# Where buffers start in SBUF: the small ones moved ahead of the large ones

## The chip, the cores and the metric

The kernel runs on one core of a Trainium2 chip. The metric is the device time of one execution, in microseconds (us). Before the change it is 549.29 us, the median of 3 runs (548.44 to 549.41).

## The reference

The input x has 4 sequences of 2048 positions with 512 channels, float32. A state-space layer runs over it forwards and backwards, each direction with parameters of its own; its output is added to x, and a layer norm follows. Then comes a product with a 512 x 512 matrix that is rounded to -1, 0 and 1 times a scale, a second residual addition and a second layer norm. Cut to what is computed:

```
def _s5(x, log_real, imag, B_real, B_imag, C_real, C_imag, D, log_Delta):
    Lam = complex(-exp(log_real), imag)             # 128 complex states
    Lambda_bar = exp(Lam * exp(log_Delta))
    B_bar = ((Lambda_bar - 1.0) / Lam)[:, None] * complex(B_real, B_imag)
    Bu = x @ B_bar.T                                # (4, 2048, 512) -> 128 states
    xs = associative_scan(x_t = Lambda_bar * x_(t-1) + Bu_t)
    return gelu(real(xs @ C_tilde.T) + D * x)       # back to 512 channels
x = layernorm(x + _s5(x, fwd) + flip(_s5(flip(x), bwd)))
scale = max(mean(abs(weight)), 1e-5)
x = layernorm(x + x @ (clip(round(weight / scale), -1, 1) * scale).T)
```

## The kernel before

All instructions of all engines are written out by hand, in Python loops over a plan that is made ahead of time, and each wait on a semaphore stands in the code. No scheduler decides the order. Every tile is a named SBUF tensor that `sb(name, shape)` (line 153) allocates: 128 partitions, and the shape after it, float32 or float32r, in each. The allocator gives out addresses within a partition in the order of the calls to `sb`, one after another, each rounded up to 32 bytes.

A sequence is cut into chunks of 512 positions (T). A step q of the plan visits a chunk in one direction: it computes the product with B (`u_products`, lines 376 to 418), rotates it by tables of sines and cosines so that the scan becomes real (`rotate_in`, VectorE), scans (`scan`, line 1048), rotates back (`rotate_out`), computes the product with C (`y_products`, lines 420 to 443), takes the gelu (ScalarE, line 656) and adds (GpSimd, line 900). When both directions of a chunk are done, four row blocks of it, two at a time (a "pair"), go through the transposes (line 462), the product with the ternary matrix (`feed_forward`, lines 465 to 481) and the second norm.

To keep float32 accuracy with float32r products, each operand is split in a high part, made on ScalarE, and a low part, made on GpSimd (x_hi and x_lo, st_hi and st_lo, s_hi and s_lo, bt_hi and bt_lo, ct_hi and ct_lo); each product is then made of three (for the ternary matrix, two) matmuls. A matmul has a moving operand, which streams 512 columns through the array, and weights of 128 columns, which are loaded ahead of it. For the three families of large matmuls these are:

| product | lines | moving operand | weights | matmuls in all |
|---|---|---|---|---|
| u (with B) | 403, 408, 413 | x_hi, x_lo | bt_hi, bt_lo | 624 |
| u, chunks 2 and 4 of the plan | the same | s_hi, s_lo, used as a second home of x | bt_hi, bt_lo | 96 |
| y (with C) | 433, 435, 441 | st_hi, st_lo | ct_hi, ct_lo | 768 |
| f (ternary matrix) | 474, 479 | wc | s_hi, s_lo | 512 |

The u matmuls alternate between two PSUM banks; the y matmuls write one bank twice or four times in a row, then another; the f matmuls write one bank eight times in a row. In the steady part TensorE does in each step: 8 transposes, 12 y, 16 f, 12 y and 24 u. The first chunk's u (line 397) is a float32 product of x_b with the raw B in g, and takes two instructions a matmul.

SyncE issues all DMAs: loads of x into x_a and x_b, weights into g, and the result out of res.

Of the kernel before, what the change touches and what calls it, by code (L numbers as in the profile page):

```python
# [6 lines left out]
P = 128  # L7
# [3 lines left out]
HB = H // P  # L11
# [18 lines left out]

Half = namedtuple("Half", "visit scan")


def plan():

    halves = []
    for b in range(NB):
        for i in range(NK):
            for d in (F_, B_):
                back, c = SCANS[d][i]  # L40
                halves.append(Half((b, ORDER[i], d), (b - back, c, d) if b >= back else None))
    return halves + [Half(None, s) for s in TAIL]


HALVES = plan()
NV = 2 * NB * NK
SCANNED = [h.scan for h in HALVES if h.scan]
NUMBER = {s: n for n, s in enumerate(SCANNED)}
AT = {s: q for q, s in enumerate(h.scan for h in HALVES) if s}


def live(q):
    return HALVES[q].visit is not None and HALVES[q].visit == HALVES[q].scan


def opens(s):

    b, c, d = s
    return NUMBER[s] < NUMBER[(b, c, 1 - d)]


def chunks_by_end():

    out, at = [], 0
    for s in SCANNED:
        if not opens(s):
            at = max(at + 2, AT[s] + 3)
            out.append((s[0], s[1], at))
    return out


FEEDS = chunks_by_end()
PAIRS = {}
for f_, (b_, c_, q_) in enumerate(FEEDS):
# [1 line left out]
    PAIRS[q_ + 1] = 2 * f_ + 1  # L76
END = max(PAIRS)
FEED_OF = {(b_, c_): f_ for f_, (b_, c_, _) in enumerate(FEEDS)}


def slots(spans, n):

# [5 lines left out]
        out[key], before[key] = i, who[i]  # L88
        held[i], who[i] = end, key
    return out, before  # L90

V_SLOT, V_BEFORE = slots([(HALVES[q].visit, q, AT[HALVES[q].visit]) for q in range(NV) if not live(q)], 4)
# [14 lines left out]
Y_AT[0], Y_AT[2] = 3, 6  # L109
Y_OF = {q: n for n, q in Y_AT.items()}  # L110


def feed_set(q):

    if q <= TAIL_AT:
        return 2
    if q < ALONE:
        return 0 if (q - TAIL_AT) % 2 else 2
    return (1, 0, 2)[(q - ALONE) % 3]


STEP_OF = {p: q for q, p in PAIRS.items()}
SET_BEFORE = {}
for p_ in sorted(STEP_OF):
    SET_BEFORE[p_] = max((o for o in range(p_) if feed_set(STEP_OF[o]) == feed_set(STEP_OF[p_])), default=None)


def feed_bank(pf, pu, pair, k):
    i = feed_set(STEP_OF[pair])
    return pf[:, k, :] if i == 2 else pu[:, i, k, :]  # L130


def scan_banks(q):

# [3 lines left out]
    d = HALVES[q].scan[2]  # L138
    return 1 - d if beside(q) else d


def beside(q):
    return LEAD <= q <= TAIL_AT and not live(q)


def build(nc, x_d, bt_d, ct_d, wt_d, d_d, par_d, out_d):
    f32, f32r = mybir.dt.float32, mybir.dt.float32r
# [4 lines left out]
    with ctx:  # L152
        def sb(name, shape, dt=f32):
            return ctx.enter_context(nc.sbuf_tensor(name, [P] + shape, dt))

        def sem(name):
            return ctx.enter_context(nc.semaphore(name))

        x_a = sb("x_a", [HB, T])
        x_b = sb("x_b", [2, HB, T])  # L160
        x_hi = sb("x_hi", [HB, T], f32r)
# [4 lines left out]
        ct_hi = sb("ct_hi", [4, H], f32r)  # L166
        ct_lo = sb("ct_lo", [4, H], f32r)
        wc = sb("wc", [HB, H], f32r)
        d_sb = sb("d_sb", [2, HB])
        tab = sb("tab", [2, 2, T])  # L170

        v = sb("v", [4, 2, T])
# [1 line left out]
        st = sb("st", [2, T])  # L174
        st_hi = sb("st_hi", [2, T], f32r)
        st_lo = sb("st_lo", [2, T], f32r)
        carry = sb("carry", [2, 2, 2])

        g = sb("g", [NG, HB, T])
        g2 = sb("g2", [2, 2, T])  # L180
# [2 lines left out]
        r = sb("r", [HB, W])  # L183
        square, copied = sb("square", [2, H]), sb("copied", [2, H])
        res = sb("res", [TB, H])

        square_sum, plain_sum, eps_term = sb("square_sum", [2]), sb("plain_sum", [2, 2]), sb("eps_term", [2, 2])
        stats = sb("stats", [2, 6])
        mv = sb("mv", [2, 2])
        stats_r, mv_r, r_var = sb("stats_r", [2, 6]), sb("mv_r", [2, 2]), sb("r_var", [2, 2])  # L190
        mean_term = sb("mean_term", [2])
        var_e = sb("var_e", [2])
        var = sb("var", [2])
        neg_mean = sb("neg_mean", [2])
        rstd = sb("rstd", [2])
        shift = sb("shift", [2])

        ident = sb("ident", [P])
        over_h = sb("over_h", [P])
        minus_half = sb("minus_half", [2])  # L200
        rho = sb("rho", [2])
        scale, inv_scale, eps_2 = sb("scale", [1]), sb("inv_scale", [1]), sb("eps_2", [1])

        pu = ctx.enter_context(nc.psum_tensor("pu", [P, 2, 2, T], f32))
        py = ctx.enter_context(nc.psum_tensor("py", [P, 2, T], f32))
# [41 lines left out]
        below = g[:, 4, :, :]  # L247
        ternary = res[:, :, :]
        ct_part = (res[:, :, :], g[:, 4, :, :])
        th_hi = sb("th_hi", [2], f32r)  # L250

        par = sb("par", [6])
        log_re_delta, lambda_im = par[:, 0:4], par[:, 4:6]
        exps = sb("exps", [4])
        minus_re, delta = exps[:, 0:2], exps[:, 2:4]
        e_const = sb("e_const", [4])
        pairs = sb("pairs", [13, 2])
        (exponent, theta, turns, th_lo, lam_re, lam_im, is_small, keep, modulus, temp, lr, li,
         first_cos) = (pairs[:, i, :] for i in range(13))
        first_phase = sb("first_phase", [2, 2])  # L260
        first_sin = sb("first_sin", [2])
        gain = sb("gain", [3, 2])
        abs_sum, half_scale = sb("abs_sum", [1]), sb("half_scale", [1])
# [929 lines left out]
                variance(PAIRS[q])  # L1193
            final(PAIRS[END], 1)


# [30 lines left out]
```

## Time and profile before

| what | value |
|---|---|
| median of 3 runs | 549.29 us |
| time of the profiled execution | 549.43 us |
| its span, first to last instruction | 547.6 us |
| TensorE matmul busy | 523.7 us, 96% |
| VectorE, GpSimd, ScalarE busy | 443.6, 444.1, 398.1 us |
| mean granted clock of TensorE | 0.996 |
| DMA | 68.62 MB, mean 125 GB/s |

TensorE's records overlap, since a matmul begins before the one ahead of it has left the array: a record of 0.39 us says little. What a matmul costs in a row of matmuls is the distance from its start to the next one's start, and that is read from the start column of a timeline, over a dozen matmuls or more. An engine named in the chain of waits is one whose work the end of the kernel hung on.

### The profile page before, as it was taken

The numbers are of one execution on the slowest core, as the hardware profiler recorded it, in microseconds if no ns is written. First come the engines' busy times: TensorE is split into PE (matmuls) and PEld (weight loads), VectorE is DVE, ScalarE is ACT, GpSimd is POOL, SyncE is SP. The second block draws the span as 40 slices with busy tenths as digits, with TensorE's granted clock in tenths as the row PEclk, the third lists the DMA queues.
The fourth block names the chain that finished last, engine by engine and source line by source line (L and its number), as shares of the span: only waits on it lengthen the run. The fifth ranks groups of instructions, "written<-read, shape, count | busy, mean of one in ns | idle before, by whom it ended". The sixth has DMA issues, their size and how long they took to land.

```text
span 547.6 us, 7110 instructions
## 1 busy us (share of the span) xinstructions
PE 523.7 (96%) x2340; PEld 416.9 (76%) x2340; DVE 443.6 (81%) x682; ACT 398.1 (73%) x636; POOL 444.1 (81%) x263
## 2 busy tenths in 40 slices
PE   9799999979999999999999999999999999899995
PEld 7387877767887888787887888877887887677783
DVE  8969998994888777998679678899679787797585
ACT  3755453677878778786977878787787878797872
POOL 7999675988879879697878969698796967699973
PEclk9989999999999999999999999999999999999999
DMA  7422233322534433253441434344341235331233
GB/s 279 181 79 77 78 113 116 127 104 78 192 117 154 153 115 117 95 175 116 153 155 48 183 111 160 117 154 149 126 156 51 96 116 192 116 116 39 78 116 116
DMA packets 19812, 68.62 MB, mean 125 GB/s; under 512 B 2368, under 2 KB 3392, under 8 KB 15680
## 3 DMA queue, kind: packets, MB, share of 16 engines
q1 hardware_dynamic: 19776, 68.17, 35.0%
q8 instruction: 19, 0.31, 0.2%
q14 instruction: 17, 0.14, 0.1%
HBM read 51.39 MB, written 16.78 MB: 124 GB/s over the span
## 4 chain that ended last, share of the span: by engine, by line
PE 67%; DVE 13%; POOL 9%; issue 5%; ACT 4%; POOLq 0%; DVEq 0%; ACTq 0%
PE py L441 8%; PE py L433 7%; PE pu L403 7%; PE py L435 7%; PE pu L413 7%; PE pu L408 7%; PE pf L479 7%; PE pf L474 6%; PE pf L461 3%; DVE pu L1068 3%; PE pu L397 3%; POOL rstd L880 2%; POOL st_lo L873 2%; POOL s_lo L887 2%; DVE stats L1098 2%
## 5 line engine op out<-in xcount | busy, mean ns | idle before, releaser
L433 PE MATMUL py<-st_hi,ct_hi 128*128 128x512 f32 x256 | 103.8, 405 | 4.3 <-ACT py L631 4.0
L435 PE MATMUL py<-st_hi,ct_lo 128*128 128x512 f32 x256 | 101.1, 395 | 0.0
L900 POOL TENSOR_TENSOR g<-g 128x1024 f32<-128x1024 f32 x32 | 77.8, 2435 | 22.0 <-ACT g L656 21.9
L656 ACT ACTIVATE g<-py 128x1024 f32<-128x1024 f32 x64 | 65.2, 1018 | 41.3 <-PE py L441 41.3
L900 POOL TENSOR_TENSOR g<-g,x_b 128x1024 f32<-128x1024 f32 x32 | 78.9, 2466 | 18.6 <-ACT g L656 18.6
L873 POOL TENSOR_TENSOR st_lo<-st,st_hi 128x1024 fp32r<-128x1024 f32 x32 | 78.3, 2448 | 15.8 <-ACT st_hi L602 15.8
L1038 DVE TENSOR_TENSOR prod<-pu,tab 128x1024 f32<-128x1024 f32 x32 | 39.2, 1224 | 63.0 <-PE pu L413 61.9
L887 POOL TENSOR_TENSOR s_lo<-g,s_hi 128x1024 fp32r<-128x1024 f32 x32 | 77.0, 2407 | 11.8 <-ACT s_hi L677 11.7
L631 ACT ACTIVATE py<-x_b,d_sb 128x512 f32<-128x512 f32 x124 | 80.8, 682 | 5.5
L441 PE MATMUL py<-st_lo,ct_hi 128*128 128x512 f32 x256 | 70.2, 396 | 2.6 <-POOL st_lo L873 2.6
L403 PE MATMUL pu<-x_hi,bt_hi 128*128 128x512 f32 x208 | 65.2, 395 | 3.6 <-issue 3.6
L602 ACT ACTIVATE st_hi<-st 128x1024 fp32r<-128x1024 f32 x32 | 33.9, 1058 | 46.9 <-PE py L441 46.9
L413 PE MATMUL pu<-x_lo,bt_hi 128*128 128x512 f32 x208 | 65.0, 394 | 0.0
L408 PE MATMUL pu<-x_hi,bt_lo 128*128 128x512 f32 x208 | 64.7, 392 | 0.0
L433 PEld LDWEIGHTS py<-st_hi,ct_hi 128*128 128x128 f32 x256 | 48.0, 188 | 18.0 <-issue 7.7
L441 PEld LDWEIGHTS py<-st_lo,ct_hi 128*128 128x128 f32 x256 | 47.8, 187 | 15.0 <-POOL st_lo L873 3.5
L479 PE MATMUL pf<-wc,s_lo 128*128 128x512 f32 x208 | 57.2, 396 | 1.5 <-POOL s_lo L887 1.3
L863 POOL TENSOR_TENSOR x_lo<-x_a,x_hi 128x1024 fp32r<-128x1024 f32 x24 | 57.7, 2410 | 0.0
L474 PE MATMUL pf<-wc,s_hi 128*128 128x512 f32 x208 | 56.9, 395 | 0.0
L435 PEld LDWEIGHTS py<-st_hi,ct_lo 128*128 128x128 f32 x256 | 48.1, 188 | 10.1
L403 PEld LDWEIGHTS pu<-x_hi,bt_hi 128*128 128x128 f32 x208 | 39.5, 191 | 12.7 <-issue 4.0
L880 POOL TENSOR_TENSOR rstd<-var,minus_half 128x2 f32<-128x2 f32 x32 | 29.0, 907 | 23.9 <-DVE var L1113 15.8
(147 smaller groups left out, 1084.9 us busy)
## 6 DMA issues: line engine op xcount, KB each, us to landing
x_b<-x_dram SPq DMA_DIRECT2D x29, 1024.0 KB, 4.9
out_dram<-res SPq DMA_DIRECT2D x64, 256.0 KB, 2.1
x_a<-x_dram SPq DMA_DIRECT2D x28, 512.0 KB, 3.7
x_b<-x_dram SPq DMA_DIRECT2D x4, 512.0 KB, 8.0
g<-bt_dram SPq DMA_DIRECT2D x2, 512.0 KB, 5.8
g<-ct_dram SPq DMA_DIRECT2D x1, 1024.0 KB, 8.9
g<-wt_dram SPq DMA_DIRECT2D x1, 1024.0 KB, 11.7
x_a<-x_dram SPq DMA_DIRECT2D x1, 1024.0 KB, 7.4
```

The source lines that it names most:

```text
L403: nc.tensor.matmul(pu[:, d, c, :], bt_hi[:, h, 2 * d + c, :], hi[:, h, :], start=(h == 0), stop=False)
L408: nc.tensor.matmul(pu[:, d, c, :], bt_lo[:, h, 2 * d + c, :], hi[:, h, :], start=False, stop=False)
L413: mm = nc.tensor.matmul(pu[:, d, c, :], bt_hi[:, h, 2 * d + c, :], lo[:, h, :], start=False, stop=(h == HB - 1))
L433: nc.tensor.matmul(py[:, k, :], ct_hi[:, 2 * d + c, P * h:P * h + P], st_hi[:, c, :], start=False, stop=False, skip_group_check=True)
L435: nc.tensor.matmul(py[:, k, :], ct_lo[:, 2 * d + c, P * h:P * h + P], st_hi[:, c, :], start=False, stop=False, skip_group_check=True)
L441: mm = nc.tensor.matmul(py[:, k, :], ct_hi[:, 2 * d + c, P * h:P * h + P], st_lo[:, c, :], start=False, stop=(c == 1), skip_group_check=True)
L474: nc.tensor.matmul(bank, s_hi[:, pair % 2, h, P * k:P * k + P], wc[:, h, :], start=False, stop=False, skip_group_check=True)
L479: mm = nc.tensor.matmul(bank, s_lo[:, pair % 2, h, P * k:P * k + P], wc[:, h, :], start=False, stop=(h == HB - 1), skip_group_check=True)
L631: nc.scalar.activation(py[:, k, :], xb_of(n)[:, h, :], ACT.Identity, scale=d_sb[:, d, h:h + 1]).then_inc(seeded, 1)
L873: nc.gpsimd.tensor_tensor(st_lo[:, :, :], st[:, :, :], st_hi[:, :, :].bitcast(f32), ALU.subtract).then_inc(st_lo_ready, 1)
L887: nc.gpsimd.tensor_tensor(s_lo[:, pair % 2, :, :], g[:, G_SLOT[FEEDS[f][0:2]], :, W * e:W * e + W], s_hi[:, pair % 2, :, :].bitcast(f32), ...
L900: nc.gpsimd.tensor_tensor(total, total, other, ALU.add).then_inc(added, 1)
```

## The change

The calls of `sb` are put in another order. Small tensors (up to 512 bytes in a partition) are allocated first, the large ones after them, in the order that they had among themselves; five small ones stay behind the large ones. No other line is changed: every engine has the same instructions in the same order with the same waits, and only the addresses in them differ.

Ahead of the first `sb` lie 16,384 bytes that the runtime reserves and four constants that take 128 bytes, so that the first tensor began at byte 16,512. The small tensors that now come first take it to 18,432, which is 9 x 2048. Each large tensor is a multiple of 2048 bytes long, so each of them starts at a multiple of 2048. The start of each tensor, as the remainder of its address by 2048:

| tensors | before | after |
|---|---|---|
| x_a, x_b, x_hi, x_lo, bt_hi, bt_lo, ct_hi, ct_lo, wc | 128 | 0 |
| tab, v, prod, st, st_hi, st_lo | 160 | 0 |
| g, g2, s_hi, s_lo, r, square, copied, res | 192 | 0 |
| d_sb 128, carry 160, square_sum 192, ... minus_half 1728, rho 1760, exps 1952, e_const 1984 | as named | the same |
| pairs | 2016 | 0 |

Blocks inside a large tensor lie at multiples of 512 bytes from its start, for weights too (128 columns of 4 bytes). The partition is filled up to byte 227,588 before and after.

```diff
@@ build
-        x_a = sb("x_a", [HB, T])
-        x_b = sb("x_b", [2, HB, T])
...
-        wc = sb("wc", [HB, H], f32r)
         d_sb = sb("d_sb", [2, HB])
-        tab = sb("tab", [2, 2, T])
...
-        st_lo = sb("st_lo", [2, T], f32r)
         carry = sb("carry", [2, 2, 2])
-        g = sb("g", [NG, HB, T])
...
-        res = sb("res", [TB, H])
         square_sum, plain_sum, eps_term = sb("square_sum", [2]), sb("plain_sum", [2, 2]), sb("eps_term", [2, 2])
...
         ident = sb("ident", [P])
         over_h = sb("over_h", [P])
...
+        th_hi = sb("th_hi", [2], f32r)
+        par = sb("par", [6])
+        exps = sb("exps", [4])
+        e_const = sb("e_const", [4])
+        first_phase = sb("first_phase", [2, 2])
+
+        x_a = sb("x_a", [HB, T])
+        x_b = sb("x_b", [2, HB, T])
+        x_hi = sb("x_hi", [HB, T], f32r)
+        x_lo = sb("x_lo", [HB, T], f32r)
...
+        wc = sb("wc", [HB, H], f32r)
+        tab = sb("tab", [2, 2, T])
+        v = sb("v", [4, 2, T])
...
+        g = sb("g", [NG, HB, T])
...
+        res = sb("res", [TB, H])
```

## Rows read from the trace of the kernel before

**Rows 1.** Page, part 1: busy us and share of the span of each engine, with instructions.

```profile
PE 523.7 (96%) x2340; PEld 416.9 (76%) x2340; DVE 443.6 (81%) x682; ACT 398.1 (73%) x636; POOL 444.1 (81%) x263
```

**Rows 2.** Page, part 4: the chain that ended last, by engine.

```profile
PE 67%; DVE 13%; POOL 9%; issue 5%; ACT 4%; POOLq 0%; DVEq 0%; ACTq 0%
```

**Rows 3.** Chain that ended last, by line; then pieces: start us, us, what.

```profile
by line: PE py L441 7.6%; PE py L433 7.3%; PE pu L403 7.2%; PE py L435 7.2%; PE pu L413 7.1%; PE pu L408 7.1%; PE pf L479 6.6%; PE pf L474 6.1%; issue 5.1%; PE pf L461 3.0%; DVE pu L1068 2.7%; PE pu L397 2.5%; POOL rstd L880 2.5%; POOL st_l
...
8.62 13.73 PE pu L397 x32
...
515.19 0.94 PE pu L474 x4
...
536.45 0.93 PE pu L479 x4
```

**Rows 4.** Timeline of PE, 335 to 364 us: start us, us, engine line.

```profile
335.04 0.40 PE L433 MATMUL py<-st_hi,ct_hi 128*128 128x512 f32 x1
...
337.84 0.63 PE L403 MATMUL pu<-x_hi,bt_hi 128*128 128x512 f32 x2
...
339.23 0.62 PE L403 MATMUL pu<-x_hi,bt_hi 128*128 128x512 f32 x2
...
342.85 0.62 PE L413 MATMUL pu<-x_lo,bt_hi 128*128 128x512 f32 x2
343.31 1.04 PE L461 MATMUL pf<-ident,r 128*128 128x128 f32 x8
...
346.98 1.09 PE L474 MATMUL pf<-wc,s_hi 128*128 128x512 f32 x4
...
350.71 0.40 PE L433 MATMUL py<-st_hi,ct_hi 128*128 128x512 f32 x1
...
353.51 0.63 PE L403 MATMUL pu<-x_hi,bt_hi 128*128 128x512 f32 x2
```

**Rows 5.** Timeline of PE, 33 to 66 us: moving operand changes from x_hi to s_hi.

```profile
36.15 0.61 PE L413 MATMUL pu<-x_lo,bt_hi 128*128 128x512 f32 x2
...
38.87 0.61 PE L413 MATMUL pu<-x_lo,bt_hi 128*128 128x512 f32 x2
39.32 0.63 PE L403 MATMUL pu<-s_hi,bt_hi 128*128 128x512 f32 x2
...
42.08 0.39 PE L433 MATMUL py<-st_hi,ct_hi 128*128 128x512 f32 x1
...
44.87 0.62 PE L403 MATMUL pu<-s_hi,bt_hi 128*128 128x512 f32 x2
...
47.61 0.40 PE L433 MATMUL py<-st_hi,ct_hi 128*128 128x512 f32 x1
```

**Rows 6.** Windows, 100 to 480 us: PE, PEld, DVE, ACT, POOL busy, PEclk, DMA share.

```profile
100.00:480.00 380.00, 369.87 (x1687) 299.08 (x1686) 307.34 (x431) 301.08 (x512) 311.92 (x163) 1.00 0.37 131
```

**Rows 7.** Chain from 144 to 224 us, pieces: start us, us, what.

```profile
153.12 1.23 DVE prod L1038
...
168.02 0.78 ACT res L702
168.94 1.06 PE pf L461 x8
...
216.30 1.23 DVE prod L1038
```

**Rows 8.** Groups of instructions on POOL by line and shape: busy us, mean ns.

```profile
L873 POOL TENSOR_TENSOR st_lo<-st,st_hi 128x1024 fp32r<-128x1024 f32 x32 | 78.3, 2448 | 15.8 <-ACT st_hi L602 15.8
...
L887 POOL TENSOR_TENSOR s_lo<-g,s_hi 128x1024 fp32r<-128x1024 f32 x32 | 77.0, 2407 | 11.8 <-ACT s_hi L677 11.7
L863 POOL TENSOR_TENSOR x_lo<-x_a,x_hi 128x1024 fp32r<-128x1024 f32 x24 | 57.7, 2410 | 0.0
```

**Rows 9.** Who waited for whom: us in total, times, longest us.

```profile
DVE prod L1038 <- PE pu L413: 61.9, 18, 6.4
...
PE pf L461 <- ACT res L702: 3.1, 7, 1.0
```

More of the change, by code:

```diff
@@ L157, in sem @@
             return ctx.enter_context(nc.semaphore(name))
-        x_a = sb("x_a", [HB, T])
-        x_b = sb("x_b", [2, HB, T])
-        x_hi = sb("x_hi", [HB, T], f32r)
-        x_lo = sb("x_lo", [HB, T], f32r)
-        bt_hi = sb("bt_hi", [HB, 4, P], f32r)
-        bt_lo = sb("bt_lo", [HB, 4, P], f32r)
-        ct_hi = sb("ct_hi", [4, H], f32r)
-        ct_lo = sb("ct_lo", [4, H], f32r)
-        wc = sb("wc", [HB, H], f32r)
-        d_sb = sb("d_sb", [2, HB])
-        tab = sb("tab", [2, 2, T])
-        v = sb("v", [4, 2, T])
-        prod = sb("prod", [2, T])
-        st = sb("st", [2, T])
-        st_hi = sb("st_hi", [2, T], f32r)
-        st_lo = sb("st_lo", [2, T], f32r)
-        carry = sb("carry", [2, 2, 2])
-        g = sb("g", [NG, HB, T])
-        g2 = sb("g2", [2, 2, T])
-        s_hi = sb("s_hi", [2, HB, W], f32r)
-        s_lo = sb("s_lo", [2, HB, W], f32r)
-        r = sb("r", [HB, W])
-        square, copied = sb("square", [2, H]), sb("copied", [2, H])
-        res = sb("res", [TB, H])
+        d_sb = sb("d_sb", [2, HB])
+        carry = sb("carry", [2, 2, 2])
         square_sum, plain_sum, eps_term = sb("square_sum", [2]), sb("plain_sum", [2, 2]), sb("eps_term", [2, 2])
@@ L202, in build @@
         scale, inv_scale, eps_2 = sb("scale", [1]), sb("inv_scale", [1]), sb("eps_2", [1])
+        th_hi = sb("th_hi", [2], f32r)
[7 more added lines that the diff above has]
+        x_lo = sb("x_lo", [HB, T], f32r)
+        bt_hi = sb("bt_hi", [HB, 4, P], f32r)
+        bt_lo = sb("bt_lo", [HB, 4, P], f32r)
+        ct_hi = sb("ct_hi", [4, H], f32r)
+        ct_lo = sb("ct_lo", [4, H], f32r)
+        wc = sb("wc", [HB, H], f32r)
+        tab = sb("tab", [2, 2, T])
+        v = sb("v", [4, 2, T])
+        prod = sb("prod", [2, T])
+        st = sb("st", [2, T])
+        st_hi = sb("st_hi", [2, T], f32r)
+        st_lo = sb("st_lo", [2, T], f32r)
+        g = sb("g", [NG, HB, T])
+        g2 = sb("g2", [2, 2, T])
+        s_hi = sb("s_hi", [2, HB, W], f32r)
+        s_lo = sb("s_lo", [2, HB, W], f32r)
+        r = sb("r", [HB, W])
+        square, copied = sb("square", [2, H]), sb("copied", [2, H])
+        res = sb("res", [TB, H])
         pu = ctx.enter_context(nc.psum_tensor("pu", [P, 2, 2, T], f32))
@@ L249, in build @@
         ct_part = (res[:, :, :], g[:, 4, :, :])
-        th_hi = sb("th_hi", [2], f32r)
-        par = sb("par", [6])
         log_re_delta, lambda_im = par[:, 0:4], par[:, 4:6]
-        exps = sb("exps", [4])
         minus_re, delta = exps[:, 0:2], exps[:, 2:4]
-        e_const = sb("e_const", [4])
         pairs = sb("pairs", [13, 2])
@@ L259, in build @@
          first_cos) = (pairs[:, i, :] for i in range(13))
-        first_phase = sb("first_phase", [2, 2])
         first_sin = sb("first_sin", [2])
```

## The prediction

> **What bounds the kernel now.** I read the busy times first, then the chain that ended last, then the timeline of TensorE, and the groups of the other engines last. TensorE is busy for 96% of the span, the others for 73 to 81% [rows 1]. In the chain it has 67%, VectorE 13%, GpSimd 9% [rows 2]. Between 100 and 480 us its granted clock is 1.00, the 2.4 GHz level [rows 6], so no time lies in the clock. The reader should see that TensorE works almost without a pause, and that what can shorten the kernel is the distance between matmuls, or the few stretches where another engine leads. Those have one form: VectorE begins a chunk at 153.12, and its steps and those of GpSimd and ScalarE behind them lead until TensorE's transposes start at 168.94; the next begins at 216.30 [rows 7]. Of the 63.2 us of such a round TensorE leads 47.4 us, three quarters.
>
> The timeline gives the distance between matmul starts, all with 512 columns. The last 16 of a row of u matmuls, 339.23 to 342.85, take 3.62 us, 226 ns each; the first six of the same row, from 337.84, take 1.39 us, 232 each; all 24, to 343.31, 227.9. Twelve y matmuls from 335.04 to 337.84 take 233.3 each, and another twelve from 350.71 to 353.51 the same; sixteen f matmuls from 346.98 to 350.71 take 233.1 [rows 4]. So y and f cost some 6 to 7 ns more than u, for the same columns, element type and clock.
>
> Why? They differ in three things: PSUM banks (u alternates), which operand repeats, and addresses. Two readings speak for addresses. First, u itself changes pace when only its moving operand is elsewhere: twelve u from 36.15 to 38.87 stream x_hi (remainder 128) at 226.7 ns; the twelve right behind them, with the same weights and banks, stream s_hi (remainder 192) from 39.32 to 42.08 at 230.0, and a later twelve, 44.87 to 47.61, at 228.3 [rows 5]. Second, y goes to the other bank after every four or two matmuls and f after every eight, and both keep 233, so a bank used twice in a row is an unlikely cause. With remainders the table of the change reads: u 128 moving and 128 weights, fast; u from s_hi 192 and 128, slower; y 160 and 128, and f 128 and 192, slowest. Where moving operand and weights start at the same remainder, matmuls are nearest to 213 ns, my estimate for 512 columns at one a cycle of 2.4 GHz.
>
> The Trainium skill says otherwise. Its page "SBUF — State Buffer", section "Who interferes with whom", gives TensorE two read ports of its own, one for the moving operand and one for weights, and says it never waits on anyone. By that rule, placement would not change the distances and the kernel would stay where it is, as in the second rival below. Rows 5 weigh against it here, since there the distance follows the operand.
>
> **The change, part by part.** No instruction is added, removed or moved, and no wait; only addresses differ. So there are four terms.
>
> *y and f.* Afterwards all four operands have remainder 0, the same for moving and weights, as u has now. I take them to u's mean over a row, with its slow start: about 227.5 ns in place of 233.2, so 5.7 ns each. On the chain y has 7.6 + 7.3 + 7.2 = 22.1% and f into pf 6.6 + 6.1 = 12.7% [rows 3], together 34.8% of 547.6, 190.6 us. The f matmuls of the tail that go into pu are listed apart, in 16 pieces of four matmuls from 515.19 to 536.45, 0.94 us each [rows 3], another 15 us. That is 206 us, or 883 matmuls of 233.2 ns, and 883 x 5.7 ns is 5.0 us. The 1280 y and f matmuls as a whole would save 7.3 us; the rest falls where VectorE leads, and becomes a wait of TensorE for the transposes' bank, today 3.1 us in 7 waits [rows 9]. Bounds: nothing (the distances stay) and 17.5 ns each (below, first rival).
>
> *u.* It is at equal remainders already. What may go is the slow start of its rows, since the y matmuls ahead then have the same pace. On the chain u has 7.2 + 7.1 + 7.1 = 21.4%, 117 us or 514 matmuls of 227.9; at 1 ns each that is 0.5 us. Bounds: from +2.8 us, if u falls to y's pace, to the loss of its whole excess over 213 ns.
>
> *GpSimd, ScalarE, VectorE.* The low part of the states (remainder 160) takes 2448 ns, those of the sums (192) 2407 and of x (128) 2410 [rows 8]. If the 40 ns are from its place, the few such instructions on the chain, inside GpSimd's 9%, win under 0.3 us; if all slow by as much, they lose as much. VectorE waits 61.9 us for u in any case [rows 9], so anything small on it is covered outside its own stretches. I take zero for all three.
>
> *DMA.* Its engines are 37% busy in the steady part [rows 6], and loads come ahead of use, so I take zero; cover gone would show as a wait of ScalarE for x.
>
> Sum: 549.43 (the profiled execution, 1.8 us of it outside the span, unchanged) minus 5.0 minus 0.5 is 543.9 us. The profiled execution is 0.1 us from the median of the runs, so the sum stands for that too. A count by rounds agrees: three TensorE-led steps of 40 y and f matmuls in each round of 63.2 us win 0.68 us, and with the stretch ahead of the first round and the tail behind the last this again comes to about 5 us.
>
> **Rivals.** *Better than u.* Remainder 128 may itself be costly, and 0 free. For it: rows of u begin at 232 and settle at 226, neither of which is 213. The float32 product of line 397 shows what no loss looks like: 32 instructions in 13.73 us [rows 3], 429 ns each, 2.4 over two passes of 213.3. Every matmul at 215.7 ns would save 17.5 x 883 + 12.2 x 514 ns, 21.7 us, giving 527.7; other engines are busy for 81% and would take some of that. Half of it is 538.6. Against it: that product reads at twice the time a column, which can hide a loss that stays. [...]
>
> *Nothing changes.* The pace follows the pattern of operands and banks, not their places, and only the 96 u matmuls from s_hi win 2 ns each, 0.2 us. For it: y and f differ from u in the pattern too, and both sit at the same 233 though their remainders differ. 549.2.
>
> *Slower.* Now every large buffer starts at the same remainder, so the moving operand, the weights of the next matmul and the buffers the other engines touch run through the same places at the same time. If such coincidence costs, u pays: 514 x 5.4 ns (227.9 to 233.3) is 2.8 us, y and f stay, 552.2 us. Against it: u has that coincidence today and is the fastest. It decides if u in the middle of a row needs over 230 ns.
>
> **How the numbers follow.** Forecast 0.52, better than u 0.10, nothing 0.26, slower 0.12. A measurement of this kernel tells 0.2%, 1.1 us, from no change. Faster: 0.52 + 0.10 + 0.02 from the third case, 0.64; same 0.25; slower 0.11. The forecast's own range is 542 to 546. The range has to reach no change, since that case holds a quarter: 550.0; below, to half of the best case: 538.5.
>
> **What would show it.** y and f at 226 to 229 ns from start to start in the middle of a row, the first six u of a row no slower than the rest, u from s_hi at the pace of u from x_hi, the round of 63.2 us shorter by about 0.7 us, and VectorE's stretch as long as before. Wrong if y and f stay at 233 (nothing), if all three fall well under 226 (better than u), or if the distances fall but the rounds don't, which would mean that another engine sets them.

## The result, and the profile after

The changed kernel takes 545.13 us, the median of 4 runs (544.06 to 545.44), against 549.35 us for the kernel before beside it (548.44 to 550.10). The ratio is 0.9913, 95% interval 0.9898 to 0.9927: 0.87% faster, between 4.0 and 5.6 us. The forecast was 543.9, with a range of 538.5 to 550.0. The profiled execution took 544.06 us, 5.4 less than the profiled one before, with a span of 542.2. It was the fastest of the four, at a mean granted clock of 0.994; the others had 0.988 to 0.991 and took 1.0 to 1.4 us longer.

Line numbers in the code are 13 lower than before (L403 is L390, L433 is L420, L474 is L461). First the page's busy times and its chain by engine, which answer to [rows 1, 2]:

```profile
PE 515.8 (95%) x2340; PEld 416.6 (77%) x2340; DVE 445.2 (82%) x682; ACT 398.3 (73%) x636; POOL 441.8 (81%) x263
...
PE 67%; DVE 13%; POOL 10%; issue 5%; ACT 4%; POOLq 0%; DVEq 0%; ACTq 0%
```

TensorE is busy for 7.9 us less with the same 2340 matmuls, its weight loads for as long as before (416.6 and 416.9 us), the other three engines for at most 2.3 us more or less, and the chain has the same shares to within one per cent of the span. Where TensorE's time went, its timeline shows, in the place that answers to [rows 4] (start us, us, line; a row of y begins at 331.79, of u at 334.51, the transposes at 339.96, f at 343.59, y again at 347.22):

```profile
331.79 0.39 PE L420 MATMUL py<-st_hi,ct_hi 128*128 128x512 f32 x1
...
334.51 0.61 PE L390 MATMUL pu<-x_hi,bt_hi 128*128 128x512 f32 x2
...
335.87 0.61 PE L390 MATMUL pu<-x_hi,bt_hi 128*128 128x512 f32 x2
...
339.96 1.03 PE L448 MATMUL pf<-ident,r 128*128 128x128 f32 x8
...
343.59 1.07 PE L461 MATMUL pf<-wc,s_hi 128*128 128x512 f32 x4
...
347.22 0.39 PE L420 MATMUL py<-st_hi,ct_hi 128*128 128x512 f32 x1
```

Twelve y take 2.72 us, 226.7 ns from start to start (before 233.3); 24 u take 5.45, 227.1 (227.9); the first six of them 1.36, 226.7 (232); sixteen f 3.63, 226.9 (233.1). All three families now run at one pace, which u alone had, and u's slow start is gone. Over all neighbouring starts in the trace, the first of a row left out, the means are 228.0 for y (before 233.1), 227.1 for f (233.1), 226.9 for u (228.1) and 227.0 for u from s_hi (228.9). At the 2.4 GHz level 226.7 ns is 544 cycles, for 512 columns.

The chain from 144 to 224 us, which answers to [rows 7]: VectorE's stretch from its start to the transposes, and the start of the next.

```profile
151.81 1.23 DVE prod L1025
...
167.63 1.07 PE pf L448 x8
...
214.22 1.23 DVE prod L1025
```

The stretch is as long as before, 167.63 - 151.81 = 15.82 us (168.94 - 153.12 = 15.82), and the round is 62.41 us in place of 63.18: 0.77 less, all of it where TensorE leads. Of the waits, those that moved (us, times, longest us), against [rows 9]:

```profile
DVE prod L1025 <- PE pu L400: 56.6, 16, 6.3
...
ACT st_hi L589 <- PE py L428: 28.9, 18, 3.5
ACT st_hi L589 <- DVE st L1075: 17.4, 9, 3.7
...
PE pf L448 <- ACT res L689: 4.9, 7, 1.2
```

The transposes now wait 4.9 us for the bank that ScalarE frees, in place of 3.1, and in nine steps the high part of the states waits for VectorE (before, all its listed waits were for y, 46.9 us in 27): with quicker matmuls other engines are late next. VectorE's own wait for u fell from 61.9 to 56.6 us.

GpSimd's low parts, against [rows 8] (columns as there):

```profile
L860 POOL TENSOR_TENSOR st_lo<-st,st_hi 128x1024 fp32r<-128x1024 f32 x32 | 77.4, 2418 | 16.2 <-ACT st_hi L589 16.2
L874 POOL TENSOR_TENSOR s_lo<-g,s_hi 128x1024 fp32r<-128x1024 f32 x32 | 76.8, 2401 | 11.8 <-ACT s_hi L664 11.7
L850 POOL TENSOR_TENSOR x_lo<-x_a,x_hi 128x1024 fp32r<-128x1024 f32 x24 | 57.8, 2413 | 0.0
```

The states' one went from 2448 to 2418 ns; the other two stay within 6 ns. More on this under the second and third run, and under the small differences.

### The profile page after: what moved, and what is told of

Same layout as the page of the kernel before. It is cut to its first block, busy times and chain, and to the rows that moved or that the text cites. A ratio compares the mean times of both kernels' runs of the same rounds, so it can differ in the third digit from the quotient of the medians.

```text
span 542.2 us, 7110 instructions
## 1 busy us (share of the span) xinstructions
PE 515.8 (95%) x2340; PEld 416.6 (77%) x2340; DVE 445.2 (82%) x682; ACT 398.3 (73%) x636; POOL 441.8 (81%) x263
## 4 chain that ended last, share of the span: by engine, by line
PE 67%; DVE 13%; POOL 10%; issue 5%; ACT 4%; POOLq 0%; DVEq 0%; ACTq 0%
PE py L428 7%; PE py L420 7%; PE pu L400 7%; PE pu L390 7%; PE pu L395 7%; PE py L422 7%; PE pf L466 6%; PE pf L461 6%; PE pf L448 3%; DVE pu L1055 3%; PE pu L384 3%; POOL rstd L867 3%; POOL st_lo L860 2%; POOL s_lo L874 2%; DVE stats L1085 2%
## 5 line engine op out<-in xcount | busy, mean ns | idle before, releaser
L420 PE MATMUL py<-st_hi,ct_hi 128*128 128x512 f32 x256 | 102.6, 401 | 4.6 <-ACT py L618 4.5
L422 PE MATMUL py<-st_hi,ct_lo 128*128 128x512 f32 x256 | 100.0, 391 | 0.0
L860 POOL TENSOR_TENSOR st_lo<-st,st_hi 128x1024 fp32r<-128x1024 f32 x32 | 77.4, 2418 | 16.2 <-ACT st_hi L589 16.2
L1025 DVE TENSOR_TENSOR prod<-pu,tab 128x1024 f32<-128x1024 f32 x32 | 39.2, 1224 | 57.9 <-PE pu L400 56.6
L874 POOL TENSOR_TENSOR s_lo<-g,s_hi 128x1024 fp32r<-128x1024 f32 x32 | 76.8, 2401 | 11.8 <-ACT s_hi L664 11.7
L428 PE MATMUL py<-st_lo,ct_hi 128*128 128x512 f32 x256 | 68.8, 390 | 2.7 <-POOL st_lo L860 2.7
L390 PE MATMUL pu<-x_hi,bt_hi 128*128 128x512 f32 x208 | 64.7, 392 | 3.7 <-issue 3.7
L420 PEld LDWEIGHTS py<-st_hi,ct_hi 128*128 128x128 f32 x256 | 48.1, 188 | 17.3 <-issue 7.1
L850 POOL TENSOR_TENSOR x_lo<-x_a,x_hi 128x1024 fp32r<-128x1024 f32 x24 | 57.8, 2413 | 0.0
L466 PE MATMUL pf<-wc,s_lo 128*128 128x512 f32 x208 | 56.0, 391 | 1.7 <-POOL s_lo L874 1.7
L461 PE MATMUL pf<-wc,s_hi 128*128 128x512 f32 x208 | 55.7, 389 | 0.0
L390 PEld LDWEIGHTS pu<-x_hi,bt_hi 128*128 128x128 f32 x208 | 39.3, 190 | 12.3 <-issue 4.1
```

Of the source, the lines that this page charges most:

```text
L390: nc.tensor.matmul(pu[:, d, c, :], bt_hi[:, h, 2 * d + c, :], hi[:, h, :], start=(h == 0), stop=False)
L420: nc.tensor.matmul(py[:, k, :], ct_hi[:, 2 * d + c, P * h:P * h + P], st_hi[:, c, :], start=False, stop=False, skip_group_check=True)
L422: nc.tensor.matmul(py[:, k, :], ct_lo[:, 2 * d + c, P * h:P * h + P], st_hi[:, c, :], start=False, stop=False, skip_group_check=True)
L428: mm = nc.tensor.matmul(py[:, k, :], ct_hi[:, 2 * d + c, P * h:P * h + P], st_lo[:, c, :], start=False, stop=(c == 1), skip_group_check=True)
L461: nc.tensor.matmul(bank, s_hi[:, pair % 2, h, P * k:P * k + P], wc[:, h, :], start=False, stop=False, skip_group_check=True)
L466: mm = nc.tensor.matmul(bank, s_lo[:, pair % 2, h, P * k:P * k + P], wc[:, h, :], start=False, stop=(h == HB - 1), skip_group_check=True)
```

## The experiments

Two theories of addresses were to be told apart: that the pace hangs on the *difference* between the starts of the moving operand and the weights, and that it hangs on each operand's *own boundary*. A third, that the pattern of operands or banks sets it, had fallen with the result, since pattern and banks are unchanged. All kernels are the changed kernel with starts moved by small pads; large buffers at another remainder were put behind the others, each group behind its pad. Each kernel was timed beside the kernel before, on the same chip.

**All at 32.**

```diff
+        sb("pad_32", [8])
         x_a = sb("x_a", [HB, T])
```

> All large buffers start at remainder 32 of 2048, so moving operand and weights are still at equal remainders, but none at a multiple of 64. If the pace hangs on the difference between the two starts: u, y and f all stay at 226.7 ns from start to start and the time at 545.1 us (544 to 546). If it hangs on each operand's own boundary: all three families go to 233 ns or more, u too, and the time to 549.4 plus 2.8 for u, 552 us (550 to 554).

Measured: 545.2 us, ratio to before 0.9908 (0.9891 to 0.9926), the same as the changed kernel. TensorE's timeline (y from 333.08, u from 335.80, transposes, f from 344.88, y from 348.51):

```profile
333.08 0.39 PE L418 MATMUL py<-st_hi,ct_hi 128*128 128x512 f32 x1
...
335.80 0.62 PE L388 MATMUL pu<-x_hi,bt_hi 128*128 128x512 f32 x2
...
341.24 1.04 PE L446 MATMUL pf<-ident,r 128*128 128x128 f32 x8
...
344.88 1.07 PE L459 MATMUL pf<-wc,s_hi 128*128 128x512 f32 x4
...
348.51 0.39 PE L418 MATMUL py<-st_hi,ct_hi 128*128 128x512 f32 x1
```

y takes 226.7 ns, u 226.7, f 226.9, though no operand starts at a multiple of 64. So multiples of 64 bytes or more are not what makes it faster, and neither are the multiples of 2 KB of the change; the difference of the starts, which is still zero, fits.

**Only the states at 32; only the sums at 64.**

```diff
+        sb("pad_32", [8])
+        st_hi = sb("st_hi", [2, T], f32r)
+        st_lo = sb("st_lo", [2, T], f32r)
```

> Only st_hi and st_lo, the moving operands of y, start at remainder 32; everything else at 0. Both theories of addresses: y back at 233.3 ns, f and u stay at 226.7; y has about 519 matmuls on the chain, 519 x 6.6 ns = 3.4 us, so 548.5 us (547.5 to 549.5). If a good part of the gain came from elsewhere than the matmuls' pace: under 547 us.

```diff
+        sb("pad_64", [16])
+        s_hi = sb("s_hi", [2, HB, W], f32r)
+        s_lo = sb("s_lo", [2, HB, W], f32r)
```

> Only s_hi and s_lo start at remainder 64: weights of f, and moving operand of the 96 u matmuls that use them. Difference of starts: f back at 233 ns, those 96 at 229, y and other u at 226.7; about 364 matmuls of f on the chain x 6.4 ns = 2.3 us, 547.4 us (546.5 to 548.3). Own boundary of 64 bytes: nothing changes, 545.1 us; own boundary of 128: as with the difference.

Measured: 548.91 us with the states at 32 (0.9979, 0.9968 to 0.9990) and 547.0 with the sums at 64 (0.9953, 0.9939 to 0.9968). In the first y is back at 233.3 ns, in the second f at 233.4, and the other of the two keeps 226.8 to 227.4 once its rows have run for eight matmuls. In the first kernel's timeline f runs from 347.13 to 350.78 and y from there to 353.58:

```profile
347.13 1.09 PE L459 MATMUL pf<-wc,s_hi 128*128 128x512 f32 x4
...
350.78 0.40 PE L418 MATMUL py<-st_hi,ct_hi 128*128 128x512 f32 x1
...
353.58 0.63 PE L388 MATMUL pu<-x_hi,bt_hi 128*128 128x512 f32 x2
```

Sixteen f in 3.65 us, 228.1 each; twelve y in 2.80, 233.3. Beside the kernel with all at 32, on the same chip, y alone is worth 3.7 us and f with the u from s_hi 1.8; together 5.5, and the whole gain there was 5.1. By the ratios it is 3.9 and 2.5 us, of 5.1; the intervals leave each of the two uncertain by about 1 us. As far as these runs can tell, the matmuls' pace is all of the gain. GpSimd, too, speaks against a part of its own: with the sums at 64, where the states and their parts all start at 0, its states' instruction is slow again:

```profile
L858 POOL TENSOR_TENSOR st_lo<-st,st_hi 128x1024 fp32r<-128x1024 f32 x32 | 78.4, 2449 | 15.6 <-ACT st_hi L587 15.6
```

2449 ns, as before the change; in the kernel with everything at 32 it took 2419. These 30 ns do not follow its buffers' place. The instruction took 2418 to 2426 ns in four kernels (the changed one, all at 32, the one with differences of 256, and the one with 64 and 32 weight columns) and 2448 to 2455 in the others; what the 30 ns hang on stays open.

**Differences of 128 bytes.**

```diff
+        sb("pad_128", [32])
+        bt_hi = sb("bt_hi", [HB, 4, P], f32r)
+        bt_lo = sb("bt_lo", [HB, 4, P], f32r)
+        st_hi = sb("st_hi", [2, T], f32r)
+        st_lo = sb("st_lo", [2, T], f32r)
+        s_hi = sb("s_hi", [2, HB, W], f32r)
+        s_lo = sb("s_lo", [2, HB, W], f32r)
```

> bt, st and s start at remainder 128, all else at 0: y streams at 128 with weights at 0, f and u stream at 0 with weights at 128, u from s_hi has both at 128. Difference of starts: y, f and most u at 229 ns or more (above 548 us), u from s_hi at 226.7. Own boundary (128 bytes or less): all at 226.7, 545.1 us. A third outcome, some pair under 226.7 ns, would say that equal starts are not the best that placement can do.

Measured: 552.05 us, ratio 1.0038 (1.0023 to 1.0053), slower than the kernel before. y from 337.43, u from 340.22, transposes, f from 349.48 to 353.21:

```profile
337.43 0.40 PE L418 MATMUL py<-st_hi,ct_hi 128*128 128x512 f32 x1
...
340.22 0.63 PE L388 MATMUL pu<-x_hi,bt_hi 128*128 128x512 f32 x2
...
345.82 1.03 PE L446 MATMUL pf<-ident,r 128*128 128x128 f32 x8
...
349.48 1.09 PE L459 MATMUL pf<-wc,s_hi 128*128 128x512 f32 x4
...
353.21 0.40 PE L418 MATMUL py<-st_hi,ct_hi 128*128 128x512 f32 x1
```

y takes 232.5, u 233.3, f 233.1 ns. Every operand is at a multiple of 128 and every family is slow; u, fast in both kernels, is slow for the first time. Together with the kernel with all at 32, this rules out the own boundary. The u from s_hi, with both at 128, has 227.7 late in its rows.

**Differences of 256 bytes, and u at +32.**

```diff
+        sb("pad_32", [8])
+        x_hi = sb("x_hi", [HB, T], f32r)
+        x_lo = sb("x_lo", [HB, T], f32r)
+        sb("pad_256", [56])
+        st_hi = sb("st_hi", [2, T], f32r)
...
+        s_lo = sb("s_lo", [2, HB, W], f32r)
```

> Starts: st and s at 256, x_hi and x_lo at 32, all else 0. So moving minus weights is +256 for y, -256 for f, +32 for u, +256 for the u from s_hi. If the pace hangs on that difference and only multiples of 512 are free: all three at 229 to 233.5 ns and the time 551 to 553 us. If it repeats every 256 bytes: y, f and u from s_hi at 226.7, u at 233, 545.1 + 514 x 6.6 ns = 548.5 us. If half a block of weights apart is best: y or f under 226.7 and the time under 545 with u's 3.4 us taken off.

Measured: 547.13 us, ratio 0.9958 (0.9941 to 0.9974). y from 335.01, u from 337.73, transposes, f from 346.98 to 350.61:

```profile
335.01 0.39 PE L419 MATMUL py<-st_hi,ct_hi 128*128 128x512 f32 x1
...
337.73 0.63 PE L389 MATMUL pu<-x_hi,bt_hi 128*128 128x512 f32 x2
...
343.33 1.03 PE L447 MATMUL pf<-ident,r 128*128 128x128 f32 x8
...
346.98 1.07 PE L460 MATMUL pf<-wc,s_hi 128*128 128x512 f32 x4
...
350.61 0.39 PE L419 MATMUL py<-st_hi,ct_hi 128*128 128x512 f32 x1
```

y 226.7 and f 226.9 at differences of +256 and -256, u 233.3 at +32. So starts 256 bytes apart do as well as equal ones. The slow u costs 0.45% against the changed kernel's ratio, 2.5 us; the two intervals leave 1.2 to 3.7 us, so the 3.4 that 514 x 6.6 ns makes is not refuted.

**Other signs, other sizes.** Three kernels, each with a difference of its own for each family.

```diff
+        sb("pad_32", [8])
+        ct_hi = sb("ct_hi", [4, H], f32r)
+        ct_lo = sb("ct_lo", [4, H], f32r)
+        sb("pad_64", [8])
+        x_hi = sb("x_hi", [HB, T], f32r)
+        x_lo = sb("x_lo", [HB, T], f32r)
+        wc = sb("wc", [HB, H], f32r)
```

> Starts: ct at 32, wc and x at 64, all else 0. Moving minus weights is -32 for y, +64 for f, +64 for u, 0 for the u from s_hi; so y and f have the difference of before with the other sign, and u has the +64 that the u from s_hi had (228.8 ns). If the sign doesn't matter: y 233.3, f 233.1. If only the family's pattern of operands decides how much a difference costs: u 229. If +64 is a cheap difference whatever the family: f 229 too. Time 549 to 552 us in all of these; under 548 only if a sign is free.

```diff
+        def shifted(name, k, n, form, **sizes):
+            whole = sb(name, [2 * n + 8], f32r)
+            return [whole[:, k + i * n:k + i * n + n].rearrange(form, **sizes) for i in range(2)]
+        st_hi, st_lo = shifted("st_split", 4, 2 * T, "p (c t) -> p c t", c=2)
+        bt_hi = sb("bt_hi", [HB, 4, P], f32r)
+        bt_lo = sb("bt_lo", [HB, 4, P], f32r)
+        x_hi, x_lo = shifted("x_split", 1, HB * T, "p (h t) -> p h t", h=HB)
+        wc = sb("wc", [HB, H], f32r)
+        s_hi, s_lo = shifted("s_split", 2, 2 * HB * W, "p (s h w) -> p s h w", s=2, h=HB)
```

> Small differences: moving minus weights is +16 bytes for y, +4 for u, -8 for f. If the difference counts to the byte, all three at 229 to 233.5 ns, 551 to 553 us. If only lines of 16 bytes count: u and f near 226.7, y slow, 548.5 us. If lines of 32 or more: all at 226.7 and 545.1 us.

```diff
+        sb("pad_96", [24])
+        st_hi = sb("st_hi", [2, T], f32r)
...
+        s_lo = sb("s_lo", [2, HB, W], f32r)
+        sb("pad_256", [40])
+        wc = sb("wc", [HB, H], f32r)
+        x_split = sb("x_split", [2 * HB * T + 16], f32r)
+        x_hi, x_lo = (x_split[:, 12 + i * HB * T:12 + (i + 1) * HB * T].rearrange("p (h t) -> p h t", h=HB)
+                      for i in range(2))
```

> Moving minus weights is +96 for y, +160 for f, +48 for u and +96 for the u from s_hi (starts: st and s 96, wc 256, x_hi and x_lo 304, all else 0). Of the differences run so far only multiples of 256 gave 226.7 ns, +64 gave 228.7, the others 230.7 to 236.5. If equal starts are the best there is: all of these at 228 or more, 549 to 552 us. If the two reads only have to keep out of each other's way, some difference should beat equal starts: a family under 226 ns, down to the 213 of one column a cycle, and the time under 547.

Measured: 548.72 us (ratio 0.9981, 0.9965 to 0.9997), 549.11 (0.9990, 0.9979 to 1.0001) and 552.03 (1.0034, 1.0014 to 1.0054). The times of the first two lie below what was expected, the last one's at the upper end. The table has the mean distance between starts, from the ninth matmul of a row on, by moving start minus weights start. The differences are given modulo 256, since 256 apart did as well as equal; for the others this period was not tested:

| difference | ns from start to start | where |
|---|---|---|
| 0 | 226.7 to 227.4 | u, y, f in the changed kernel, all at 32, and +-256 |
| +4 | 236.7 | u |
| +16 | 231.4 | y |
| +32 | 233.2 to 233.3 | y before and with the states at 32; u |
| +40 | 233.1 | u from s_hi |
| +48 | 230.2 | u |
| +64 | 228.2 to 228.8 | u from s_hi before and with the sums at 64; u; f |
| +96 | 233.1 | y, u from s_hi |
| 128 | 232.6 to 233.0 | y, u, f |
| +160 | 234.2 | f |
| -64 | 233.4 | f before and with the sums at 64 |
| -32 | 233.2 | y |
| -8 | 230.7 | f |

The family plays no part where two can be compared (+32, +64, +96, 128). The sign does: +64 costs 2 ns, -64 costs 6.7. Sixteen f at +64 show it, from 346.67 to the y at 350.33, 228.8 ns each (233.1 at -64, before the change):

```profile
346.67 1.08 PE L460 MATMUL pf<-wc,s_hi 128*128 128x512 f32 x4
...
350.33 0.40 PE L419 MATMUL py<-st_hi,ct_hi 128*128 128x512 f32 x1
```

Four bytes are enough, and cost most: 24 u at +4 run from 339.05 to the transposes at 344.73, 236.7 ns each.

```profile
339.05 0.64 PE L391 MATMUL pu<-x_split,bt_hi 128*128 128x512 f32 x2
...
344.73 1.04 PE L449 MATMUL pf<-ident,r 128*128 128x128 f32 x8
```

The same kernel, the one with shifts of a few bytes, shows something else. Its TensorE is busy for 527.1 us, 11.3 more than in the changed kernel, yet by the ratios it is only 4.2 us longer; with differences of 128, TensorE is busy for 10.5 us more and the kernel is 6.9 us longer. GpSimd got faster in it:

```profile
L875 POOL TENSOR_TENSOR s_split<-g,s_split 128x1024 fp32r<-128x1024 f32 x32 | 64.1, 2003 | 12.6 <-ACT s_split L665 12.6
L851 POOL TENSOR_TENSOR x_split<-x_a,x_split 128x1024 fp32r<-128x1024 f32 x24 | 48.1, 2007 | 0.0
```

The low parts of the sums and of x take 2003 and 2007 ns in place of 2401 and 2413 in the changed kernel, and GpSimd's share of the chain falls from 10% to 6%, which fits a kernel that is shorter than TensorE's part would make it; that nothing else helps there was not shown. Here their high and low parts start 8 and 4 bytes past a multiple of 32, while g and x_a start at one; in all other kernels these buffers start at multiples of 16. The states' low part, at +16, keeps 2455. Whether the start itself counts or its distance from g and x_a was not tested, and no run has this together with equal starts on TensorE.

No difference beats equal starts on TensorE; the last kernel's timeline shows the three that were tried for that (y from 337.04, u from 339.84, transposes, f from 349.04 to 352.78: 233.3, 230.0, 233.8 ns):

```profile
337.04 0.39 PE L420 MATMUL py<-st_hi,ct_hi 128*128 128x512 f32 x1
...
339.84 0.62 PE L390 MATMUL pu<-x_split,bt_hi 128*128 128x512 f32 x2
...
345.36 1.03 PE L448 MATMUL pf<-ident,r 128*128 128x128 f32 x8
...
349.04 1.10 PE L461 MATMUL pf<-wc,s_hi 128*128 128x512 f32 x4
...
352.78 0.39 PE L420 MATMUL py<-st_hi,ct_hi 128*128 128x512 f32 x1
```

**Which weights: the matmul's own, or the next one's?** While a matmul streams, the weights of the next are loaded: in the changed kernel a u matmul starts at 350.165 us, and the load for the next one begins at 350.168 and takes 188 ns.

```diff
+        sb("pad_32", [8])
+        bt_lo = sb("bt_lo", [HB, 4, P], f32r)
+        ct_lo = sb("ct_lo", [4, H], f32r)
```

> Only ct_lo and bt_lo, the low parts of the weights, start at 32. In y two of three matmuls keep equal starts with their own weights, in u the same; f is untouched at 226.7. If the matmul's own weights matter, the slow distances stand at line 435 and 408 (their numbers in the kernel before); if it is the next matmul's weights, loaded while this one streams, they stand one matmul earlier. Time: a third to a half of y and u slow by 6.6 ns, on the chain about 1030 matmuls: 545.1 + 2.3 to 3.4 = 547.4 to 548.5 us. If one odd operand spoils the whole row: up to 552 us.

Measured: 549.22 us (0.9986, 0.9974 to 0.9999), above the range for a third to a half of the matmuls and within the last case, a whole row spoiled: u at 232.0 and y at 231.2 late in their rows, spread over all lines (a u from L388 to L393, as they are numbered there, 235, the other steps of u 230 to 234). One odd operand in three slows the whole row, and which weights count can't be read from it. A cleaner order of operands was tried next:

```diff
+        sb("pad_128", [32])
+        s_lo = sb("s_lo", [2, HB, W], f32r)
```

> Only s_lo starts at 128; f runs four matmuls with s_hi (equal starts), four with s_lo (moving minus weights -128), and again. If what counts is the weights that a matmul uses: slow distances, 233 ns, are those that begin at the four matmuls with s_lo. If it is the weights loaded meanwhile for the next one: those that begin at the last matmul with s_hi and the first three with s_lo, and the last with s_lo is fast. f's mean 230 either way, time about 546.5 us.

Measured: 546.34 us, one run. Four matmuls each of s_hi, s_lo, s_hi, s_lo start at 314.15, 315.07, 316.00 and 316.92, and y at 317.86:

```profile
314.15 1.08 PE L459 MATMUL pf<-wc,s_hi 128*128 128x512 f32 x4
315.07 1.10 PE L464 MATMUL pf<-wc,s_lo 128*128 128x512 f32 x4
316.00 1.08 PE L459 MATMUL pf<-wc,s_hi 128*128 128x512 f32 x4
316.92 1.10 PE L464 MATMUL pf<-wc,s_lo 128*128 128x512 f32 x4
317.86 0.39 PE L418 MATMUL py<-st_hi,ct_hi 128*128 128x512 f32 x1
```

The rows add up to 3.71 us for 16, 231.9 each. The start times themselves of these 16 f give fifteen distances, in ns, where h-h is from a matmul with s_hi to the next with s_hi, and h-l from one with s_hi to the first with s_lo:

```
h-h 227  h-h 227  h-h 226  h-l 233  l-l 241  l-l 232  l-l 231  l-h 232
h-h 231  h-h 227  h-h 227  h-l 232  l-l 241  l-l 232  l-l 231
```

The first slow distance begins at the last matmul with s_hi, which streams while s_lo's first weights come in. That is for the load of the next weights. But the slow part ends late too, one matmul after the last with s_lo, so the two readings are not cleanly apart. I take the start for the stronger sign, but which weights count is not shown.

**What is the rest over 213 ns?** Equal starts still leave 13.4 ns over one column a cycle.

```diff
-  nc.tensor.matmul(py[:, k, :], ct_hi[:, 2 * d + c, P * h:P * h + P], st_hi[:, c, :],
+  nc.tensor.matmul(py[0:64, k, :], ct_hi[:, 2 * d + c, P * h:P * h + 64], st_hi[:, c, :],
...
-  nc.tensor.matmul(bank, s_hi[:, pair % 2, h, P * k:P * k + P], wc[:, h, :],
+  nc.tensor.matmul(bank[0:32, :], s_hi[:, pair % 2, h, P * k:P * k + 32], wc[:, h, :],
```

> All large buffers at 0 as in the changed kernel, but y loads 64 weight columns in place of 128 and f 32, so that only part of each output tile is computed; the 512 moving columns are the same. If the 13.4 ns by which 226.7 exceeds 213.3 are what the load of the next weights takes from the stream of moving data: y at 220 ns, f at 216.7, u still 226.7, and on the chain 519 x 6.7 + 364 x 10 ns = 7.1 us less, 538 us. If they are a fixed cost of each matmul or the stream's own: all at 226.7 and 545.1 us.

```diff
-  nc.tensor.matmul(py[0:64, k, :], ct_hi[:, 2 * d + c, P * h:P * h + 64], st_hi[:, c, :],
+  nc.tensor.matmul(py[0:32, k, :], ct_hi[:, 2 * d + c, P * h:P * h + 32], st_hi[:, c, :],
...
-  nc.tensor.matmul(bank[0:32, :], s_hi[:, pair % 2, h, P * k:P * k + 32], wc[:, h, :],
+  nc.tensor.matmul(bank[0:32, :], s_hi[:, pair % 2, h, P * k + 96:P * k + P], wc[:, h, :],
```

> All large buffers at 0. y loads the first 32 weight columns of each block of 128 (bytes 0 to 128 of it), f the last 32 (bytes 384 to 512), so that only part of each output tile is computed. Modulo 256 y's weights start with the moving operand and end 128 bytes off, f's start 128 off and end with it. If the difference is counted from the weights' first column: y at 227, f at 233. If it is counted from their last column: y at 232 to 233, f at 227. If a shorter load is slower for a reason of its own (f had 231.7 with the first 32 columns, y 228.5 with 64): both about 232.

Measured: 547.12 us (0.9957, 0.9938 to 0.9977) and 547.52 (one run). Both expectations of the first failed. The loads got shorter, as its groups of weight loads show (columns: busy us, mean ns, then idle time before; u with 128 columns, y with 64, f with 32):

```profile
L400 PEld LDWEIGHTS pu<-x_lo,bt_hi 128*128 128x128 f32 x208 | 39.4, 189 | 8.4
...
L422 PEld LDWEIGHTS py<-st_hi,ct_lo 128*64 128x64 f32 x256 | 34.4, 135 | 21.2
...
L461 PEld LDWEIGHTS pf<-wc,s_hi 128*32 128x32 f32 x208 | 22.6, 108 | 24.4
```

188 to 190 ns, then 135, then 108; but the matmuls took longer, not less: y 228.5 and f 231.7 late in their rows, u 226.7. In the second kernel both y (231.5) and f (230.7) were slow, so the distance is not simply counted from the weights' first or last column; the third case expected, that a shorter load is slower for a reason of its own, comes nearest. Equal starts alone are therefore not enough for 226.7 ns: they gave it with 128 weight columns. A load of half or a quarter of the bytes does not give the 13.4 ns back. What they are stays open.

## Why the prediction was right, and where not

- *y and f would take u's pace, 227.5 ns.* Right to half a nanosecond: 228.0 and 227.1 over all rows, and 226.7 in the middle of one.
- *The reason, equal starts of moving operand and weights.* Right as against each operand's own boundary (all at 32 is as fast, all at multiples of 128 but 128 apart is slower than before). The prediction did not know that it is the remainder by 256 that has to agree; remainders by 2048 were equal here anyway.
- *The rule against it.* The Trainium skill's page "SBUF — State Buffer", section "Who interferes with whom", was weighed as saying that placement can't matter, since TensorE has two read ports of its own. The runs decide against that reading for these two: placement alone took y from 233.3 to 226.7 ns, and back to 233.3 with the states at 32. That no other engine makes TensorE wait, as the same section holds, fits: the fifteen f distances listed above come again to within 1 ns in all 20 rows of f between 140 and 441 us of that trace, whatever else runs.
- *u would win about 1 ns on the chain.* Right for the pace, 228.1 to 226.9. What the chain's 514 matmuls are worth is less sure: 6.6 ns more on u cost 2.5 us (1.2 to 3.7) in the kernel with x at 32, where the count makes 3.4. A share of the chain is the most that a group can give, as another chain may be nearly as long; the runs don't show that this is the case here.
- *1280 matmuls win 7.3 us, of which 5.0 shorten the kernel and the rest becomes wait.* TensorE's busy time fell by 7.9 us, with u's part in it, the span by 5.4; the transposes' wait rose by 1.8 us, and the round shortened by 0.77 us where 0.7 was worked out. Undone one by one, y and f are worth 3.7 and 1.8 us, each to about 1 us.
- *GpSimd: zero.* Its states' instruction did lose 30 ns, but the supposition under the bound, that its place costs 40 ns, was wrong: with its operands all at 0 it was slow again in the third run. Place can matter to GpSimd all the same, as the 0.4 us of the kernel with shifts of 4 and 8 bytes show; the change makes no such shift.
- *The sum.* 5.5 us were forecast, 5.4 came between the profiled executions, and 4.8 (4.0 to 5.6) by the ratio of all runs. The forecast lies 1.2 us under the median, which is inside the expected 542 to 546. That 5.5 and 5.4 agree so well is partly luck, as the profiled execution after the change was the fastest of its four; the mechanism is borne out by the distances, not by this.
- *Better than u, the first rival,* was not there: no family in any run went under 226.6 ns late in its rows, 11 ns above the 215.7 that this rival had worked out from the float32 product.

## What to carry to other kernels

Where TensorE runs without pause, take the distance between matmul starts family by family; families with equal shapes and types but different distances can point to placement. Give the moving operand and the weights of each product starts that are equal modulo 256 bytes (blocks inside the buffers lay at multiples of 512 in all these runs, and weights with fewer than 128 columns did not keep the best pace). The boundary that each operand starts on did not matter to the matmuls, and a pad of 32 bytes in the wrong place undid 3.7 of 5.1 us. Look at the other engines' groups after a move as well: GpSimd's low parts got 0.4 us shorter with starts 4 and 8 bytes past a multiple of 32. Such a gain is worth only its share on the chain, and less once the next engine is late.

## What the runs showed of the hardware

That the distance between the starts of float32r matmuls with 128 weight columns depends on the moving operand's start minus the weights' start: 226.7 ns at zero and at 256 bytes, 228.2 to 228.8 at +64, 230 to 237 at all others that were run, with +64 and -64 unlike. Loading 32 weight columns in place of 128 shortened the load from 188 to 108 ns and did not shorten the distance. GpSimd's subtraction of 128x1024 took 2.00 us in place of 2.40 to 2.41 where two of its three buffers started 4 or 8 bytes past a multiple of 32.

The granted clock differs between executions early in the kernel. Windows from 14 to 60 us of the changed kernel (PE, PEld, DVE, ACT, POOL busy, then the granted clock, the DMA share, GB/s) and of the kernel with all at 32, whose mean was 0.988:

```profile
14.00:28.00 14.00, 10.27 (x28) 4.99 (x27) 13.52 (x17) 9.85 (x14) 13.40 (x10) 0.98 0.41 168
28.00:60.00 32.00, 31.66 (x135) 25.77 (x134) 26.55 (x33) 17.62 (x22) 29.29 (x15) 0.96 0.27 93
```

```profile
14.00:28.00 14.00, 9.55 (x24) 4.69 (x23) 13.52 (x17) 9.84 (x14) 13.40 (x10) 0.92 0.41 167
28.00:60.00 32.00, 31.66 (x132) 25.68 (x131) 25.46 (x32) 17.52 (x22) 28.13 (x15) 0.93 0.23 77
```

The mean clock is lower there, 0.92 and 0.93 in place of 0.98 and 0.96, around the pause that TensorE makes after its first chunk, and TensorE is busy for 517.7 us in place of 515.8, at the same distances between matmuls. That the clock alone makes such a difference was not shown.
